# A chunk-parallel gated linear attention and ternary FFN layer: both chunks' state updates and values in one column-tiled block, decay factors transposed by DMA as 16-bit halves, and a new order of work

### Which function is being tuned?

```python
xn = layernorm(x)
# attention, H = 16 heads of d = 16
Q, K, V = [(xn @ W.T).reshape(B, L, H, d) for W in (Wq, Wk, Wv)]
g = clip(sigmoid(xn.reshape(B, L, H, d) @ gw.T), 1e-6, None)
log_c = clip(cumsum(log(g), axis=1), -30, 30)
Gc = (exp(log_c) + 1e-6)[..., None]
R = silu(K @ sw.T)[..., None]
S = cumsum(einsum('blhd,blhe->blhde', K, V) * R / Gc, axis=1) * Gc
attn = einsum('blhd,blhde->blhe', Q, S).reshape(B, L, D) @ Wo.T
# feed-forward, hidden 1024, rank 16, weights rounded to -1, 0, 1 times a row scale
h = bitlinear(xn, w_fc) + gate * (xn @ v.T @ fast_b.T @ u.T)
ffn = bitlinear(relu(h) ** 2, w_proj)
return x + attn + ffn
```

### What does the change do?

- `state_updates` makes the updates of both chunks at once, between `values` of chunk 0 and of chunk 1. They go to the bank of every second score block (`score_b`); `values` of the two chunks fill the four quarters of `attn_bank`, and `unit_out` multiplies both chunks by the decay in one VectorE instruction.
- `decay_rows` is gone from TensorE. `split_decay` on GpSimd writes the upper and lower 16 bits of each repeated decay factor into two tiles, `turn_decays` transposes both with one DMA transpose, and `decay_transposed` on ScalarE puts the halves together again.
- The wait of `carry_state` on `carried` moved to `diagonal_state`; the second score block of a unit waits for the state of the unit before.
- The order of calls is new on all engines, in prologue, slot and epilogue. Arithmetic is otherwise the same.

The diff without the prologues, epilogues, the slots of SyncE and ScalarE, and renamed buffers and semaphores:

```diff
@@ -210,7 +211,8 @@
         write_full = sb("write_full", [P, CH, H])
         write_rec = sb("write_rec", [P, CH, H])
         write = sb("write", [P, 2, CH, H])
-        decay_rep = sb("decay_rep", [P, CH, D])
+        decay_halves = sb("decay_halves", [P, 2, CH, D], U16)
+        turned_halves = sb("turned_halves", [P, 2, CH, KT, P], U16)
         decay_t = sb("decay_t", [P, 2, CH, KT, P])
         v_pad = sb("v_pad", [P, 2, CH, H, 2 * HD])
...
@@ -336,7 +338,7 @@
         k_full = sem("k_full")
         vg_full = sem("vg_full")
         cum_full = sem("cum_full")
-        decay_full = sem("decay_full")
+        decay_turned = [sem("decay_turned_even"), sem("decay_turned_odd")]
...
@@ -387,6 +390,7 @@
         proj_banks = [y_bank, attn_bank, y_bank, attn_bank]
 
         row_banks = [hid_bank[0], y_bank]
+        update_bank = score_bank[1]
...
@@ -481,6 +485,19 @@
                 sp.dma_start(z_stack[:, u], z16[:, u % 2].rearrange("p c n -> p (c n)"),
                              transpose=True).then_inc(z_turned[u % 2], 16)
 
+            def turn_decays(b, u):
+
+                if not exists(b):
+                    return
+                sp.wait_ge(decay_split_done, upto(b, u, 1, 0))
+                pb, pu = unit_after(b, u, -1)
+                if exists(pb):
+
+                    sp.wait_ge(decay_t_done, upto(pb, pu, 1, 0))
+                sp.dma_start(turned_halves[:].rearrange("p s c t n -> p (s c t) n"),
+                             decay_halves[:].rearrange("p s c d -> p (s c d)"),
+                             transpose=True).then_inc(decay_turned[u % 2], 16)
+
             def turn_keys(b, u):
 
                 if not exists(b):
...
@@ -618,7 +650,7 @@
                     pool.wait_ge(v_cleared, 2)
                 nc.gpsimd.tensor_tensor(v_heads(par, c, 0, H), val, fac, ALU.mult).then_inc(v_pad_done, 1)
 
-            def repeat_decay(b, u):
+            def split_decay(b, u):
 
                 if not exists(b):
                     return
@@ -626,11 +658,10 @@
                 pb, pu = unit_after(b, u, -1)
                 if exists(pb):
 
-                    pool.wait_ge(decay_full, upto(pb, pu, 1, 0))
-                nc.gpsimd.tensor_tensor(decay_rep[:].rearrange("p c (h e) -> p (c h) e", e=HD),
-                                        heads_bc(decay[:].rearrange("p c h -> p (c h)"), HD),
-                                        ones[:, 0:HD].unsqueeze(1).to_broadcast([P, CH * H, HD]),
-                                        ALU.mult).then_inc(decay_rep_done, 1)
+                    pool.wait_ge(decay_turned[pu % 2], turned_upto(pb, pu))
+                halves = decay[:].rearrange("p c h -> p (c h)").bitcast(U16).rearrange("p (x s) -> p s x", s=2)
+                nc.gpsimd.tensor_copy(decay_halves[:].rearrange("p s c (h e) -> p s (c h) e", e=HD),
+                                      heads_bc(halves, HD)).then_inc(decay_split_done, 1)
...
@@ -638,7 +669,9 @@
                     return
 
                 pool.wait_ge(state_done, states_upto(b, u, c))
-                if (u, c) == (0, 0) and exists(b - 1):
+                if (u, c) != (0, 0):
+                    pool.wait_ge(attn_full, carried_upto(b, u, c))
+                elif exists(b - 1):
                     pool.wait_ge(attn_full, carried_upto(b - 1, NU - 1, CH - 1))
                 pool.wait_ge(mask_doubled, 1)
...
@@ -654,7 +687,7 @@
                 if exists(pb):
 
                     pool.wait_ge(y_full, upto(pb, pu, 1, 0))
-                pool.wait_ge(attn_done, upto(b, u, CH, c))
+                pool.wait_ge(attn_done, upto(b, u, 1, 0))
                 nc.gpsimd.tensor_tensor(attn_h[:, u % 2, c], attn[:, c], ones[:].unsqueeze(1).to_broadcast([P, KT, P]),
                                         ALU.mult).then_inc(attn_h_done, 1)
...
@@ -678,19 +711,19 @@
 
             def slot(b, u):
                 nxt, prev, after = unit_after(b, u, 1), unit_after(b, u, -1), unit_after(b, u, 2)
-                diagonal_state(b, u, 0)
-                repeat_decay(*nxt)
-                normalise(*unit_after(b, u, 3), 0)
-                normalise(*unit_after(b, u, 3), 1)
-                xt_low(*unit_after(b, u, 3))
-                residual(*prev)
-                attn_high(b, u, 0)
-                weigh_values(*nxt, 0)
-                attn_high(b, u, 1)
-                attn_low(b, u, 0)
-                weigh_values(*nxt, 1)
-                attn_low(b, u, 1)
-                diagonal_state(b, u, 1)
+                diagonal_state(*nxt, 1)
+                residual(b, u)
+                split_decay(*after)
+                weigh_values(*after, 1)
+                xt_low(*unit_after(b, u, 5))
+                attn_high(*nxt, 0)
+                attn_high(*nxt, 1)
+                diagonal_state(*after, 0)
+                attn_low(*nxt, 0)
+                normalise(*unit_after(b, u, 6), 0)
+                attn_low(*nxt, 1)
+                normalise(*unit_after(b, u, 6), 1)
+                weigh_values(*unit_after(b, u, 3), 0)
...
@@ -955,21 +997,22 @@
                 pb, pu = unit_after(b, u, -1)
                 if exists(pb):
 
-                    act.wait_ge(decay_rep_done, upto(pb, pu, 1, 0))
+                    act.wait_ge(decay_split_done, upto(pb, pu, 1, 0))
                     act.wait_ge(write_step, upto(pb, pu, 2, 0))
                 nc.scalar.activation(decay[:], log_c[:], ACT.Exp, scale=-1.0).then_inc(decay_done, 1)
 
             def decay_transposed(b, u):
                 if not exists(b):
                     return
-                act.wait_ge(decay_full, upto(b, u, 1, 0))
+                act.wait_ge(decay_turned[u % 2], turned_upto(b, u))
                 pb, pu = unit_after(b, u, -2)
                 if exists(pb):
 
-                    act.wait_ge(attn_done, upto(pb, pu, CH, CH - 1))
+                    act.wait_ge(attn_done, upto(pb, pu, 1, 0))
                 if first_of_all(b, u):
                     act.wait_ge(rank_filled, 2)
-                nc.scalar.activation(decay_t[:, u % 2], front_a[:].rearrange("p (c t n) -> p c t n", c=CH, t=KT),
+                words = decay_t[:, u % 2].rearrange("p c t n -> p (c t n)").bitcast(U16).rearrange("p (x s) -> p s x", s=2)
+                nc.scalar.activation(words, turned_halves[:].rearrange("p s c t n -> p s (c t n)"),
                                      ACT.Copy).then_inc(decay_t_done, 1)
...
@@ -1650,8 +1714,8 @@
 
                 if not exists(b) or (u, c) == (NU - 1, CH - 1):
                     return
-                dve.wait_ge(values_done, upto(b, u, CH, c))
-                update = attn_bank[:, 2 * P:3 * P].rearrange("p (t n) -> p t n", t=KT)
+                dve.wait_ge(updates_done, upto(b, u, 1, 0))
+                update = update_bank[:, c * P:c * P + P].rearrange("p (t n) -> p t n", t=KT)
 
                 if (u, c) == (0, 0):
                     if exists(b - 1):
@@ -1659,25 +1723,20 @@
                     nc.vector.tensor_copy(state[:], update).then_inc(state_done, 1)
                 else:
                     dve.wait_ge(state_diag_done, states_upto(b, u, c) - 1)
-                    dve.wait_ge(attn_full, carried_upto(b, u, c))
                     dve.wait_ge(state_done, states_upto(b, u, c) - 1)
                     nc.vector.tensor_tensor(state[:], state[:], update, ALU.add).then_inc(state_done, 1)
 
-            def chunk_out(b, u, c):
-                if not exists(b):
-                    return
-                par = u % 2
-                if (u, c) == (0, 0):
-                    dve.wait_ge(values_done, upto(b, u, CH, c))
-                else:
-                    dve.wait_ge(attn_full, carried_upto(b, u, c))
+            def unit_out(b, u):
+                if not exists(b):
+                    return
+                dve.wait_ge(attn_full, carried_upto(b, u, CH - 1))
                 dve.wait_ge(decay_t_done, upto(b, u, 1, 0))
                 pb, pu = unit_after(b, u, -1)
                 if exists(pb):
 
-                    dve.wait_ge(attn_l_done, upto(pb, pu, CH, c))
-                nc.vector.scalar_tensor_tensor(out=attn[:, c], in0=decay_t[:, par, c], scalar=1e-6,
-                                               in1=attn_bank[:, 0:2 * P].rearrange("p (t n) -> p t n", t=KT),
+                    dve.wait_ge(attn_l_done, upto(pb, pu, CH, CH - 1))
+                nc.vector.scalar_tensor_tensor(out=attn[:], in0=decay_t[:, u % 2], scalar=1e-6,
+                                               in1=attn_bank[:].rearrange("p (c t n) -> p c t n", c=CH, t=KT),
                                                op0=ALU.add, op1=ALU.mult).then_inc(attn_done, 1)
 
...
@@ -1707,35 +1766,34 @@
 
             def slot(b, u):
                 nxt, prev, after = unit_after(b, u, 1), unit_after(b, u, -1), unit_after(b, u, 2)
-                stats_of(*unit_after(b, u, 3))
-                mask(b, u, 0, 0)
-                mask(b, u, 0, 1)
-                queries_low(*nxt)
-                mask(b, u, 0, 2)
```

(253 more changed lines are left out.)

824 lines of the change are left out of this document (406 added, 418 removed).

### What did one profiled run look like?

How to read it: one execution, slowest core, us unless ns; L and a number is a source line. 1 busy time by engine, 2 the same in 40 slices (tenths; PEclk the granted TensorE clock), 3 DMA queues, 4 the chain that set the end, 5 groups by cost and what they waited for, 6 DMA issues and landing times.

```text
span 670.2 us, 21517 instructions
## 1 busy us (share of the span) xinstructions
PE 647.2 (97%) x7862; PEld 564.2 (84%) x7862; DVE 489.0 (73%) x1245; ACT 419.1 (63%) x999; POOL 339.6 (51%) x434
## 2 busy tenths in 40 slices
PE   3879999999999999999999999999999999999997
PEld 3668888888888888888888888888888888888886
DVE  4798986777777677777777777776777776767564
ACT  2577656667756656775566677566567755666771
POOL 4775585344555444455544445554444555443344
PEclk9999999999999999999999999999999999999999
DMA  9244374354444435554554645554454444435220
GB/s 317 71 104 109 75 148 118 104 128 119 99 106 123 111 101 131 115 108 108 113 107 110 125 104 116 108 119 99 117 131 109 106 112 113 102 100 116 68 53 33
DMA packets 153001, 74.66 MB, mean 111 GB/s; under 512 B 84528, under 2 KB 152368, under 8 KB 152896
## 3 DMA queue, kind: packets, MB, share of 16 engines
q1 hardware_dynamic: 150656, 70.66, 45.4%
q10 hardware_dynamic: 2240, 2.62, 1.1%
HBM read 12.43 MB, written 8.39 MB: 31 GB/s over the span
## 4 chain that ended last, share of the span: by engine, by line
PE 90%; POOL 4%; DMA 2%; issue 1%; DVE 1%; SPq 1%; ACT 1%; POOLq 0%; DVEq 0%; ACTq 0%
PE y_bank L2215 16%; PE attn_bank L2159 8%; PE hid_b L2194 8%; PE hid_a L2194 8%; PE front_b L2084 7%; PE y_bank L2229 7%; PE front_a L2065 6%; PE front_b L2046 6%; PE attn_bank L2173 4%; PE score_a L2125 4%; PE score_b L2125 4%; PE attn_bank L2144 3%; PE hid_a L2196 2%; PE hid_b L2196 2%; PE front_a L2109 2%; DMA x_sb<-in_x 2%
## 5 line engine op out<-in xcount | busy, mean ns | idle before, releaser
L645 POOL TENSOR_TENSOR state_diag<-state,state_mask 128x256 f32<-128x256 f32 x56 | 41.3, 738 | 186.1 <-DVE state L1664 142.1
L2215 PE MATMUL y_bank<-wproj_t,sq_h 128*128 128x256 f16 x512 | 117.1, 273 | 0.0
L2215 PE MATMUL y_bank<-wproj_t,sq_l 128*128 128x256 f16 x512 | 117.0, 273 | 0.0
L1645 DVE TENSOR_TENSOR masked<-score_a,shapes_sb 128x512 f32<-128x512 f32 x128 | 87.7, 686 | 26.6 <-PE score_a L2125 26.5
L1692 DVE TENSOR_TENSOR sq_l<-relu_sq,sq_h 128x512 f16<-128x512 f32 x128 | 99.6, 780 | 2.5 <-ACT sq_h L999 2.0
L1645 DVE TENSOR_TENSOR masked<-score_b,shapes_sb 128x512 f32<-128x512 f32 x128 | 87.5, 683 | 18.1 <-PE score_b L2125 18.1
L1008 ACT ACTIVATE relu_sq<-relu_sq 128x512 f32<-128x512 f32 x128 | 81.5, 636 | 3.3 <-DVE sq_l L1692 0.6
L999 ACT ACTIVATE sq_h<-relu_sq 128x512 f16<-128x512 f32 x128 | 80.4, 629 | 1.0 <-PE y_bank L2215 0.9
L630 POOL TENSOR_TENSOR decay_rep<-decay,ones 128x512 f32<-128x512 f32 x32 | 34.5, 1078 | 81.2 <-ACT decay L960 81.2
L2194 PE MATMUL hid_b<-xt,wfc_t 128*128 128x256 f16 x512 | 73.3, 273 | 0.0
L2194 PE MATMUL hid_a<-xt,wfc_t 128*128 128x256 f16 x512 | 73.3, 273 | 0.0
(11 more groups left out here) (191 smaller groups left out, 1578.3 us busy)
## 6 DMA issues: line engine op xcount, KB each, us to landing
q_diag<-q SPq DMA_DIRECT2D x256, 64.0 KB, 2.7
k_stack<-k SPq DMA_DIRECT2D x128, 128.0 KB, 3.7
x_sb<-in_x SPq DMA_DIRECT2D x32, 256.0 KB, 3.0
out_y<-y_both SPq DMA_DIRECT2D x32, 256.0 KB, 2.4
relu_sq<-in_w_fc ACTq DMA_DIRECT2D x1, 1024.0 KB, 10.7
pj_nat<-in_w_proj ACTq DMA_DIRECT2D x1, 1024.0 KB, 13.4
y_both<-in_w_qk ACTq DMA_DIRECT2D x1, 512.0 KB, 4.4
w_stage<-in_w_qkvz_t SPq DMA_DIRECT2D x1, 512.0 KB, 6.3
```

The source lines that it names most:

```text
L1645: nc.vector.tensor_tensor(masked[:, c, g].rearrange("p (h n) -> p h n", h=4), score_bank[g % 2][:].rearrange("p (h n) -> p h n", h=4), cau ...
L2215: last = mm(y_bank[:, c * D:(c + 1) * D], part[:, q, at:at + P], wproj_t[:, 2 * q + i], start=(q == i == c == n == 0), stop=False, skip_gr ...
```

### How fast was the old version?

| | before |
|---|---|
| time, median of 3 | 673.9 us |
| profiled execution, time / span | 672.07 us / 670.2 us |
| TensorE matmul busy | 647.2 us (97%), 7862 instructions |
| VectorE / ScalarE / GpSimd busy | 489.0 us (73%) / 419.1 us (63%) / 339.6 us (51%) |
| granted TensorE clock | 0.999 |
| chain that ended last, share of TensorE | 90% |
| `state_diag` on GpSimd, mean of one | 738 ns |
| `decay_rep` on GpSimd, mean of one | 1078 ns |
| transposes of `k` by DMA, median from issue to landing | 3.6 us |
| mean busy share of the DMA engines, 80 to 600 us | 0.50 |

### What did the forecast say?

TensorE was taken to bound the kernel from 80 to 600 us; transposes (0.43 us) plus one block's entry and exit (0.26 us) save 0.69 us per unit, 20.7 us over some 30 units, predicting 653 us, range 644 to 664 us.

### Did it help?

New time over old: 0.9742, so faster.

The kernel after takes 655.2 us (median of 4 runs, 655.12 to 656.21) against 672.7 us before: a ratio of 0.9742 with a 95% interval of 0.9714 to 0.9769, 17.5 us less. The forecast was 653 us within 644 to 664 us.

What follows compares the result with a forecast made beforehand.

Steps and rivals of the forecast that it cites:

- TensorE bounds it: From 80 to 600 us TensorE is busy 519.84 of 520 us, so only shortening its own stream counts there.
- The transposes take 0.43 us per unit: The four float32 decay transposes leave TensorE's stream, saving 0.43 us per unit (307.41 to 307.84).
- A block's entry and exit cost 0.26 us: One of two column-tiled blocks per unit goes, saving TensorE 0.09 us entry and 0.17 us exit, 0.26 us in all.
- What is added lies beside the path: DMA transpose (3.6 us) and 16-bit copies on GpSimd and ScalarE, each 35 to 50% idle, stay off TensorE's path.
- The prologue may move by a few us either way: At the start, where TensorE idled 5.5 us of 20, other limits stay; the new order may shift it a few us.
- The strongest case for slower: Chunk 1's carried chain or a late decay holds TensorE 1 us per unit, 32 us: about 685 us; slower's chance 0.05.

### Why was the prediction right?

**The cause.** The kernel became 17.5 us faster because two pieces of TensorE's own stream went, and TensorE bounds nearly the whole run. A repeat is four units of 256 tokens, one sequence; there are 32 units, and the repeats compared here have no waits of TensorE. The float32 decay transposes were worth 0.425 us per unit (the kernel before with only the decay factors moved to the DMA transpose: 76.62 us per repeat against 78.32 us), and the second column-tiled block 0.33 us (77.08 us against 78.41 us, two kernels in the new order that differ in the block alone). Together this is 0.76 us. The kernel after takes 75.38 us in its one repeat without waits, 0.735 us per unit less than before; the new order by itself costs the missing 0.02 us. In its usual repeats TensorE also waits for `sq_l`, the low half of the squared hidden values and an operand of the projection; with two such waits a repeat takes 76.10 us. With GpSimd's 16-bit copy one place earlier all repeats take 75.4 us.

**"TensorE bounds it": held.** It was busy 519.84 of 520 us between 80 and 600 us before, and 515.54 us after. Its total busy time fell by 21.6 us.

**"The transposes take 0.43 us per unit": held**, at 0.425 us. The way to read it was the distance from their start to the start of the next group (307.41 to 307.84), not the 0.60 us listed, since matmuls overlap.

**"A block's entry and exit cost 0.26 us": too small.** They cost 0.33 us. The forecast took the two gaps beside a block, 0.09 us ahead of it and 0.17 us behind. In the pair of kernels that differ in one block they are 0.09 and 0.14 us. The 0.17 us rested on an overlap of 0.24 us of the last value matmul with what follows, which no row showed; in the kernel after, where value matmuls are followed by others of the same width, 1.08 us listed hold TensorE for 0.89 us, an overlap of 0.19 us. What the forecast left out is that the first group behind a block is itself slower, by 0.11 us in that pair. In this change it is the first group of `cumulate`, right behind the second block before and behind full-width matmuls after. The same two instructions hold TensorE for 0.24 us before:

```profile
303.31 0.41 PE L2096 MATMUL front_a<-log_den,shapes_sb 128*128 128x32 f32 x2
303.55 0.39 PE L2097 MATMUL front_a<-before,ones 128*128 128x32 f32 x2
```

and for 0.15 us after:

```profile
319.40 0.31 PE L2178 MATMUL front_a<-log_den,shapes_sb 128*128 128x32 f32 x2
319.55 0.39 PE L2179 MATMUL front_a<-before,ones 128*128 128x32 f32 x2
```

The page "TensorEngine Tiling (Array Packing)" of the Trainium skill, section Key Properties, says that a change of the tiling mode drains the engine. The trace agrees as far as it goes: the gaps stand where blocks of 32 columns begin and end, and between values and updates, which both use such blocks, there is none.

**"What is added lies beside the path": missed in part, for 4.7 us.** The other engines did have the room, but not the moment. The new order puts VectorE's two gate instructions, 0.18 us each before, on top of GpSimd's residual addition and 16-bit copy, where the first takes 0.53 us in nearly every unit and the second 1.06 us in 16 of 28 units between 80 and 600 us. Behind 15 of these 16, and nowhere else in that stretch, TensorE waits for `sq_l`. The chain that ended last in the kernel after shows what comes of it (start, us, what):

```profile
559.90 0.53 DVE gate_den L1640
560.42 0.98 DVE write_den L1642
561.40 0.59 DVE masked L1709
561.99 0.59 DVE attn L1738
562.59 1.39 DVE sq_l L1751
564.02 1.05 PE y_bank L2292 x8
```

Five VectorE instructions in a row hold the chain for 4.1 us, the last of them is the operand of the projection, and TensorE's matmul at 564.02 us comes 0.35 us late. With GpSimd's copy ahead of the addition the second gate instruction takes 0.17 us, no wait for `sq_l` is left, and the kernel takes 650.5 us, 4.7 us less. So the shortfall was this collision and not the copies' length: ScalarE's copy, which grew from 598 to about 1350 ns, is the same in that kernel. The collision costs time only where TensorE comes early enough to notice: with the transposes put back on TensorE, the second gate instruction takes 1.04 us in 23 of 27 units beside GpSimd's float32 repetition, and no wait for `sq_l` stands between 80 and 600 us. The transpose by DMA itself, forecast at 3.6 us from issue to landing, took 4.0 us. The page "SBUF — State Buffer" of the Trainium skill, section Who interferes with whom, says that VectorE and GpSimd share a pair of SBUF ports as an exclusive lock, and that `tensor_scalar` can take it. The stretched instructions agree with it: each ends within 0.05 us of the GpSimd instruction beside it, whatever that one's length. What decides who is held does not come out of the traces in full: in nine other units the second gate instruction also starts about 0.01 us behind the 16-bit copy and takes 0.17 us. Which port or access it is can't be seen in a trace.

**"The prologue may move by a few us either way": held.** The ninth unit starts at 186.5 us after and 186.2 us before, but TensorE had by then done some 5.5 us of later work besides (50 matmuls of 0.109 us each), so the first eight units gained about 5.2 us, where eight times 0.735 us (5.9 us) had been there to gain; two of its waits there, 1.6 us together, are not explained by the trace. At the end, from the 31st unit on, about 0.3 us was gained of 1.5 us; there a projection matmul waits 1.2 us for a bank that VectorE has to read first.

**The strongest case for slower did not come.** It had TensorE wait about 1 us per unit for the state to go from VectorE through GpSimd to the second `carried`, or for a late decay factor, and 685 us. No wait of TensorE for either is in the trace of the kernel after between 80 and 600 us. In the old order, though, the late halves do cost time: with the order of work and the two blocks left as they were and the DMA transpose of the halves from unit 5 on, the kernel takes 674.6 us against 673.3 us. It kept 0.425 us per unit in its repeats without waits and gave it all back. 6.7 us went in one wait at the end, where the transpose of another operand, ready 9 us earlier, stood behind that of the halves in SyncE's order, and more went to a granted clock of 0.56 for the 9 us behind it; four waits of up to 1 us at the starts of units took 2.8 us and are not explained.

**What the new order did.** By itself it gives nothing per unit: with transposes and second block back, a repeat takes 78.41 us against 78.32 us, and the kernel 679.1 us. It does not earn the gain. TensorE has no such wait at the end of the kernel after; which piece of the new order prevents it was not tried.

The forecast was right in the time and its direction, in part by luck. Its 20.7 us counted 0.69 us per unit over 30 units; the stream gave 0.735 us over 32, which would be 23.5 us. Against this stand some 6.6 us of waits that the forecast put at nothing: 4.7 us in the 22 middle units, where the collision delays `sq_l`, and an estimated 0.7 and 1.2 us at the start and the end. What is left is 16.9 us of the profiled span, 17.5 us of the medians. The two errors ran against each other.

### What carries over to other kernels?

Where one engine is busy 99% of the time, a change is worth what it takes from that engine's stream, read as distances between starts, with the gaps where its mode changes and the slower group behind them. A second reading is due for what moves to other engines: not whether they have room, but which instruction theirs will stand next to, on VectorE and GpSimd above all, and which transfer stands behind a new one in an in-order queue. An experiment on a pipelined kernel is best judged by its repeating part and its ends apart: here two kernels with the same saving per unit took 675 and 704 us. The two ends need care of their own: a matmul that each unit has once can start at the same time in two kernels while one of them has done 5 us more of the work.

### What did the runs show of the hardware?

- One more column-tiled block of float32 matmuls costs 0.33 us: 0.09 us ahead of it, 0.14 us where it ends, 0.11 us in the first float32 group behind it. The whole common block is 2.3 us long.
- VectorE's `tensor_scalar` on 128x32 float32 takes 0.17 to 0.18 us alone. It took 0.53 us in most units of the kernel after where GpSimd's residual addition was under way, and 1.06 us in 16 units where GpSimd's 16-bit copy had begun about 0.01 us earlier, ending within 0.05 us of that instruction each time; in nine units with the same 0.01 us it took 0.17 us.
- The granted clock was 0.91 between 20 and 40 us in the kernel after, where TensorE was busy 14.4 of 20 us, and 1.00 in the kernel before at the same busy time. What this cost was not tried.
- On GpSimd the copy that splits float32 words into 16-bit halves takes no longer than the float32 multiplication that it replaces (1060 ns for 1024 elements against 1078 ns for 512). On ScalarE putting them together is not free: 1350 ns for 1024 elements from SBUF, against 598 ns for 512 float32 from PSUM.
